# Weight staging, order of the first y, plain fp32 second layer and place of a tile table in an LRU-attention and routed-FFN kernel

**Profiler page.** The page is one execution under the profiler, slowest core; times in us unless marked ns, Lnnn a source line. Parts: engine busy times, 40 slices in busy tenths (PEclk is TensorE's granted clock), DMA queues, the critical chain, the costliest instruction groups (busy, mean ns, idle before and its releaser), DMA issues.

```text
span 323.8 us, 5178 instructions
## 1 busy us (share of the span) xinstructions
PE 282.2 (87%) x1277; PEld 212.4 (66%) x1277; DVE 251.0 (78%) x756; ACT 216.1 (67%) x482; POOL 220.5 (68%) x271
## 2 busy tenths in 40 slices
PE   8869987999999968598499999999999999999720
PEld 3425544555544636476299999999999999884200
DVE  3872852886896776899869999999999999975660
ACT  2535657357356353477369999999999999891580
POOL 6236564207877875787787888787777877785870
PEclk9979996999999987789969999999999999999985
DMA  2833434010110112216332332332332323751382
GB/s 57 251 97 96 131 90 141 0 32 30 46 50 33 41 54 71 75 40 218 118 100 74 93 89 69 90 96 80 99 86 80 98 74 100 275 230 33 89 260 65
DMA packets 27188, 31.17 MB, mean 96 GB/s; under 512 B 4632, under 2 KB 22560, under 8 KB 27160
## 3 DMA queue, kind: packets, MB, share of 16 engines
q1 hardware_dynamic: 22328, 20.89, 22.2%
q0 software_dynamic: 4832, 9.97, 9.2%
HBM read 16.99 MB, written 13.86 MB: 95 GB/s over the span
## 4 chain that ended last, share of the span: by engine, by line
PE 61%; DVE 12%; DMA 9%; issue 5%; POOL 4%; ACT 4%; SPq 2%; DVEq 1%; ACTq 0%; POOLq 0%
PE bank L1093 13%; PE bank L1095 13%; PE bank L1094 13%; PE bank L1136 5%; DMA late<-in_L_ffn_W_dram 5%; PE bank L1185 3%; PE bank L1209 3%; POOL fw L461 3%; PE bank L1158 2%; PE bank L1110 2%; DMA late<-slots_d 2%; PE bank L1122 1%; ACT fw L555 1%; PE bank L1116 1%; DMA work<-results_d 1%
## 5 line engine op out<-in xcount | busy, mean ns | idle before, releaser
L487 POOL DMA_INDIRECT results_d<-work,dest x87 | 97.9, 1126 | 26.4 <-issue 25.5
L481 POOL DMA_INDIRECT slots_d<-rows,slot_i x64 | 69.1, 1079 | 20.2 <-issue 19.6
L629 ACT ACTIVATE h<-bank,buse 128x384 f32<-128x384 f32 x116 | 67.8, 585 | 14.4 <-PE bank L1095 6.5
L983 DVE TENSOR_TENSOR h_l<-h,h_h 128x384 fp32r<-128x384 f32 x116 | 64.6, 556 | 5.7 <-ACT h_h L634 3.7
L1093 PE MATMUL bank<-h_h,wuse 128*128 128x384 f32 (+1 forms) x132 | 55.0, 417 | 2.8 <-DVE h_l L983 2.5
L1093 PE MATMUL bank<-xt_h,wuse 128*128 128x384 f32 x116 | 41.3, 356 | 6.9 <-DVE xt_l L969 3.8
L1094 PE MATMUL bank<-h_l,wuse 128*128 128x384 f32 (+1 forms) x132 | 46.5, 352 | 0.0
L1095 PE MATMUL bank<-h_h,wuse 128*128 128x384 f32 (+1 forms) x132 | 46.3, 351 | 0.0
L1136 PE MATMUL bank<-y,work 128*128 128x512 f32 x64 | 35.0, 659 | 7.0 <-ACT h L564 4.5
L946 DVE CAST wuse<-fw 128x1024 fp32r x58 | 39.7, 686 | 1.7 <-issue 1.7
L1095 PE MATMUL bank<-xt_h,wuse 128*128 128x384 f32 x116 | 40.8, 352 | 0.0
(11 more groups left out here) (218 smaller groups left out, 525.9 us busy)
## 6 DMA issues: line engine op xcount, KB each, us to landing
late<-slots_d SPq DMA_DIRECT2D x29, 195.0 KB
late<-in_L_ffn_W_dram SPq DMA_DIRECT2D x16, 256.0 KB, 2.7
work<-in_L_attn_x3d_dram SPq DMA_DIRECT2D x8, 256.0 KB, 3.4
rows<-results_d SPq DMA_DIRECT2D x4, 512.0 KB, 5.1
work<-results_d SPq DMA_DIRECT2D x4, 512.0 KB, 5.0
slots_d<-zeros SPq DMA_DIRECT2D x9, 195.0 KB, 4.9
results_d<-work,dest POOLq DMA_INDIRECT x87, 2.7
slots_d<-rows,slot_i POOLq DMA_INDIRECT x64, 2.3
```

Of the source, the lines that this page charges most:

```text
L481: pool.indirect_dma_start(out=slots_d, out_offset=bass.IndirectOffsetOnAxis(ap=slot_i[:, k, i:i + 1], axis=0), in_=rows[:, k, i, :], in_of ...
L487: pool.indirect_dma_start(out=results_d, out_offset=bass.IndirectOffsetOnAxis(ap=dest[:, SQ * g + q:SQ * g + q + 1], axis=0), in_=yo[:, g ...
L629: act.activation(h32[:, b % 2, 0:SLOTS], H_PS[b % 2][:, 0:SLOTS], ACT.Gelu, bias=buse[:, k, b:b + 1]).then_inc(sm["gelu_b"], 1)
L983: dve.tensor_tensor(ht_l[b], h32[:, b % 2, 0:SLOTS], ht_h[b].bitcast(F32), ALU.subtract).then_inc(sm["hbl_ready"], 1)
```

**Timings so far.**

| what | value |
|---|---|
| median of 3 runs (lowest to highest) | 325.16 us (324.37 to 331.17) |
| the profiled execution: time, span | 325.49 us, 323.8 us |
| PE, DVE, ACT, POOL busy in the span | 87%, 78%, 67%, 68% |
| 20 to 40 us: PE busy, granted clock | 19.13 of 20 us, 0.91 |
| 40 to 60 us: PE busy, granted clock | 17.03 of 20 us, 0.83 |
| 60 to 80 and 80 to 100 us: PE busy, clock | 19.67 and 19.67 of 20 us, 1.00 |
| 120 to 140 us: PE busy, clock | 15.33 of 20 us, 0.67 |
| 200 to 300 us: PE busy, clock | 98.59 of 100 us, 1.00 |
| ACT waiting for weight loads, 20 to 165 us | 11.7 us in 9 waits |
| POOL send-backs of results (87): busy, idle before | 97.9 us, 26.4 us (25.5 issue) |

**Computes.**

```python
# attention, x: (16, 256, 128), 32 complex states, hidden size 512
Bu = einsum('bld,nd->bln', x, gamma * (B_re + 1j * B_im))
states = scan(lam, Bu)                                   # along each sequence of 256
y = real(states @ (C_re + 1j * C_im).T) + x @ D_mat.T
a = x + sigmoid(res_logit) * (gelu_tanh(y @ W1) @ W2)
x1 = layernorm(x + a)
# FFN, 8 experts, the two best of each token
probs = softmax(x1 @ Wg); cw = weights of the top 2 of probs
out = layernorm(x1 + sum_e cw[e] * (gelu(x1 @ FW1[e] + fb1[e]) @ FW2[e] + fb2[e]))
```

**Modification.** Four edits. The staging area for the expert weights has three places of 256 KB in place of two; the third lies over a table that is used until `cs` is made, so the load of weight 2 waits for that. ScalarE copies the first y ahead of the high part of the third weight. The second attention layer multiplies all four blocks in plain fp32; before, blocks 0 and 1 were split in high and low fp32r parts and took three products each. The tile table of phase 1 is computed in the last chunk before the closing sum in place of after it. A VectorE operation that fills the decay table also reads another tensor, since its old one is now overwritten.

```diff
-SPLIT = 2
+STAGES = 3
...
-        fst = late[:, 2 * CHUNK:4 * CHUNK].rearrange("p (a h) -> p a h", a=2)
+        fst = late[:, (4 - STAGES) * CHUNK:4 * CHUNK].rearrange("p (a h) -> p a h", a=STAGES)
...
         def fw_stage(n):
-            return fst[:, n % 2, :]
+            return fst[:, (n + 1) % STAGES, :]
...
             def weights(n):
 
-                wait(sp, sm["fw_lo"], n - 1)
-                sp.dma_start(fw_stage_in(n), fw_src(n)).then_inc(fst_loaded[n % 2], 16)
-
-            for n in range(2):
+                if n == STAGES - 1:
+                    sp.wait_ge(sm["tables_ready"], 1)
+                    sp.wait_ge(sm["cs_ready"], 1)
+                wait(sp, sm["fw_lo"], n + 1 - STAGES)
+                sp.dma_start(fw_stage_in(n), fw_src(n)).then_inc(fst_loaded[n % STAGES], 16)
+
+            for n in range(STAGES - 1):
                 weights(n)
...
             for n in pieces(0):
-                weights(n + 2)
+                weights(n + STAGES - 1)
...
-                    if b < SPLIT:
-                        wait(act, sm["hl_ready"], SPLIT * (c - 1) + b + 1)
-                        act.activation(h32[:, b, :], H_PS[b % 2][:], ACT.Gelu_apprx_tanh).then_inc(sm["h_act"], 1)
-                        act.wait_ge(sm["h_act"], n + 1)
-                        wait(act, sm["z_ready"], n + 1 - HB)
-                        act.copy(h_h[:, b, :], h32[:, b, :]).then_inc(sm["hh_ready"], 1)
-                    else:
-                        wait(act, sm["z_ready"], n + 1 - HB)
-                        act.activation(h_fp[:, b - SPLIT, :], H_PS[b % 2][:], ACT.Gelu_apprx_tanh).then_inc(sm["h_act"], 1)
+                    wait(act, sm["z_ready"], n + 1 - HB)
+                    act.activation(h_fp[:, b, :], H_PS[b % 2][:], ACT.Gelu_apprx_tanh).then_inc(sm["h_act"], 1)
...
-            for n in pieces(0):
+            for n in pieces(0)[:2]:
                 weights_high(n)
             y_copy(0)
+            for n in pieces(0)[2:]:
+                weights_high(n)
             for c in range(NCH):
                 chunk(c)
...
-            def hidden_low(c, b):
-                dve.wait_ge(sm["hh_ready"], SPLIT * c + b + 1)
-                dve.tensor_tensor(h_l[:, b, :], h32[:, b, :], h_h[:, b, :].bitcast(F32), ALU.subtract).then_inc(sm["hl_ready"], 1)
...
-                hidden_low(c, 0)
-                hidden_low(c, 1)
...
+                if c == NCH - 1:
+                    route_tiles(1)
 
                 dve.wait_ge(sm["z_ready"], HB * (c + 1))
...
                 chunk(c)
-                if c >= NCH - 2:
-                    route_tiles(c + 2 - NCH)
+                if c == NCH - 2:
+                    route_tiles(0)
...
-                    if b < SPLIT:
-                        if c == 0 and b == 0:
-                            pe.wait_ge(sm["w_ready"], 1)
-                        pe.wait_ge(sm["hl_ready"], SPLIT * c + b + 1)
-                        products(Z_PS[:], w2_h[:, b * D:(b + 1) * D], w2_l[:, b * D:(b + 1) * D], h_h[:, b, :], h_l[:, b, :],
-                                 b == 0, b == HB - 1).then_inc(sm["z_ready"], 1)
-                    else:
-                        pe.wait_ge(sm["h_act"], HB * c + b + 1)
-                        mm(Z_PS[:], aw_st[:, 1, b * D:(b + 1) * D], h_fp[:, b - SPLIT, :], start=b == 0, stop=b == HB - 1).then_inc(sm["z_ready"], 1)
+                    pe.wait_ge(sm["h_act"], HB * c + b + 1)
+                    mm(Z_PS[:], aw_st[:, 1, b * D:(b + 1) * D], h_fp[:, b, :], start=b == 0, stop=b == HB - 1).then_inc(sm["z_ready"], 1)
```

More of the change, by code:

```diff
@@ L147, in build @@
         wuse = [sb(f"wuse{i}", [P, 4, H], F32R) for i in range(2)]
-        w2_h, w2_l = (wuse[1][:, n, :] for n in (2, 3))
         wg = sb("wg", [P, E])
         wgc = sb("wgc", [P, E])
-        fst = late[:, 2 * CHUNK:4 * CHUNK].rearrange("p (a h) -> p a h", a=2)
+        fst = late[:, (4 - STAGES) * CHUNK:4 * CHUNK].rearrange("p (a h) -> p a h", a=STAGES)
         fw = sb("fw", [P, E, 4 * H], F32R)
@@ L165, in build @@
         y32 = sb("y32", [P, CHUNK])
-        h32 = sb("h32", [P, 2, CHUNK])
-        h_fp = sb("h_fp", [P, HB - SPLIT, CHUNK])
-        h_h, h_l = sb("h_h", [P, HB, CHUNK], F32R), sb("h_l", [P, HB, CHUNK], F32R)
+        h32 = sb("h32", [P, 2, SLOTS])
+        h_fp = sb("h_fp", [P, HB, CHUNK])
+        h_h, h_l = sb("h_h", [P, HB, SLOTS], F32R), sb("h_l", [P, HB, SLOTS], F32R)
         rt = sb("rt", [P, CHUNK])
@@ L246, in build @@
             c_loaded res_loaded warm_ready exps_ready negnu_ready decay_ready om_ready gam_ready dve_link pool_link ones_ready sig_exp cs_ready
-            tables_ready cc_ready setup_t setup_sb w_ready wgm_ready wgc_ready fw_hi fw_lo
+            tables_ready cc_ready setup_t setup_sb wgm_ready wgc_ready fw_hi fw_lo
             xT_ready xt_sb bu_ready p_ready u_ready q_ready y_ready y_sb
-            pre_a h_act hh_ready hl_ready z_ready r_ready st_ready mv_ready ve_ready rstd_ready nmr_ready
+            pre_a h_act z_ready r_ready st_ready mv_ready ve_ready rstd_ready nmr_ready
             rt_ready row0_ready row1_ready lg_ready lg_sb
@@ L257, in build @@
         xr_loaded = [sem(f"xr_loaded{i}") for i in range(2)]
-        fst_loaded = [sem(f"fst_loaded{i}") for i in range(2)]
+        fst_loaded = [sem(f"fst_loaded{i}") for i in range(STAGES)]
         xb_loaded = [sem(f"xb_loaded{i}") for i in range(2)]
@@ L284, in fw_stage @@
         def fw_stage(n):
-            return fst[:, n % 2, :]
+            return fst[:, (n + 1) % STAGES, :]
         def fw_stage_in(n):
-            return fst[:, n % 2, :] if n < E else fst[:, n % 2, :].rearrange("p (c d) -> p c d", c=HB)
+            return fw_stage(n) if n < E else fw_stage(n).rearrange("p (c d) -> p c d", c=HB)
         def fw_dst(n, part):
@@ L346, in _ @@
             for n in pieces(0):
-                weights(n + 2)
+                weights(n + STAGES - 1)
             for c in range(NCH):
                 for n in pieces(c + 1):
-                    if n + 2 < NFW:
-                        weights(n + 2)
+                    if n + STAGES - 1 < NFW:
+                        weights(n + STAGES - 1)
                 if c + 4 < NCH:
@@ L457, in weights_low @@
             def weights_low(n):
-                pool.wait_ge(fst_loaded[n % 2], 16 * (n // 2 + 1))
+                pool.wait_ge(fst_loaded[n % STAGES], 16 * (n // STAGES + 1))
                 pool.wait_ge(sm["fw_hi"], n + 1)
@@ L552, in weights_high @@
             def weights_high(n):
-                act.wait_ge(fst_loaded[n % 2], 16 * (n // 2 + 1))
+                act.wait_ge(fst_loaded[n % STAGES], 16 * (n // STAGES + 1))
                 act.copy(fw_dst(n, 0), fw_stage(n)).then_inc(sm["fw_hi"], 1)
@@ L707, in _ @@
             dve.wait_ge(sm["decay_ready"], 1)
-            link(dve.tensor_scalar(rdec[:, :, :], ph2[:, :, :], 0.0, decay[:, 0:1], ALU.mult, ALU.add))
+            dve.wait_ge(sm["warm_ready"], 1)
+            link(dve.tensor_scalar(rdec[:, :, :], rt[:, :].rearrange("p (a s) -> p a s", a=2), 0.0, decay[:, 0:1], ALU.mult, ALU.add))
             link(dve.memset(rdec[:, :, 0:1], 0.0))
@@ L918, in _ @@
             turn_back(0)
[L920 to L923, removed]
             dve.wait_ge(sm["sig_exp"], 1)
```

**Estimate beforehand.** Expert weights bound the first 60 us, then TensorE is full and GpSimd is the second limit. Gains of 7.5 - 1.5 + 1 = 7 us, plus little of the table's 4.1, gave 318.2 us, range 314.0 to 323.0.

**Effect.** The kernel now needs 3.2% less time.

The kernel after took 315.55 us (median of 4 runs, 313.30 to 319.96) beside 325.71 us before (median of 4). The ratio is 0.968, with a 95% interval of 0.959 to 0.977: about 10 us less. In five later rounds on another chip it was 0.982 (0.973 to 0.990). In kernels that are alike up to there, the opening of chunk 3 and the norm of chunk 6 repeat within 0.1 us, the first send-back within 0.9 us (162.09 to 162.95).

A forecast was written before the change was run, and what follows sets the result against it.

The forecast's parts named there:

- The weights hold up the first three chunks, and the edits gain 7.5 us by chunk 3: First 60 us: expert weights, not TensorE, delay attention chunks; earlier y and 11.5 to 12 us chunks gain 7.5 us.
- Putting y first gives 2 us: Start of chunk 0: copying the first y before the third weight's cast starts the chunk about 2 us earlier.
- Plain fp32 costs 0.35 us a chunk, 1.5 us over chunks 3 to 6: Second attention layer, TensorE full: plain blocks add 0.35 us a chunk, giving back about 1.5 us over chunks 3 to 6.
- The statistics of chunk 6 gain 1 us beside that: Chunk 6: casts and subtractions removed from ScalarE and VectorE bring its statistics about 1 us earlier.
- The table's 4.1 us come off the path, but little of it reaches the end: Between closing sum and next statistics: nearly all 4.1 us leaves that path, but little moves the end because GpSimd limits.
- GpSimd is the second limit, and the end moves with the statistics of chunk 6: GpSimd's 87 send-backs leave 0.9 us non-issue idle, so the end moves by what chunk 6's statistics gain, 7 us.
- The reading that GpSimd waits for nothing after those statistics: GpSimd's send-backs: it last waited 3.07 us, for chunk 6's statistics; afterwards only 0.9 us idle is not issue.
- The other side, weights bound by transfers: Weights stay transfer-bound, TensorE at half clock: early gain 1 us, products cost 3, table gain lost; 327 us, slower chance 0.03.

The follow-up runs named there:

- the last experiment: Kernel after with last tile's sends before the first final norm, first tile table in chunk 5, first tile's weights picked in chunk 7: 316.78 us, ratio 0.979.

**Why the prediction was right, and which terms were mis-sized.**

The prediction was 318.2 us with a range of 314 to 323; measured were 315.55 us. The cause of the gain is the staging of the expert weights in the first 50 us. With the third stage alone in the kernel before, the time was 315.38 us (ratio 0.977, interval 0.965 to 0.990), while plain fp32 alone and the order of y alone came out at ratios of 0.998 and 0.997; with all four edits but the third stage the ratio was 0.989. In the traces the third stage alone brought GpSimd's norm of chunk 6, with which its long chain of transfers begins, 9.99 us earlier, of 11.17 us with all four edits.

The sum forecast was 7 us. The first comparison gave about 10 us and five later rounds about 6 us (ratio 0.982), since executions of the kernel before differ: both that were traced (325.49 and 325.89 us) have a stretch at half clock in the third chunk, and on other chips shorter ones of 319.71 to 324.39 us occurred, of which no trace is kept. The forecast of 7 us knew nothing of this; that it lies between the two results is luck. The terms are judged by the traces.

- *The weights hold up the first three chunks, and the edits gain 7.5 us by chunk 3.* The mechanism was right, the size too small: chunk 3 opened 10.7 us earlier (59.63 to 48.93). This is the term that was off most. The forecast took 2 us for the first y and got 2.6; it took 11.5 to 12 us for each chunk (three of these are 4 to 5.5 us less than 40.0), and chunk 0 took only 7.8 (11.2 before), as the first chunk has no logits and transposes of a chunk before it. Chunks 1 and 2 took 12.0 us, as forecast. The 10.7 us are 2.6 of the first y, 3.4 of chunk 0, 1.3 of chunk 1 and 3.4 of chunk 2. Most of the last is half clock: before, TensorE waited 2.43 us for a gelu in chunk 2, and the granted clock was 0.69 from 48 to 56 us; after, it was 1.00.
- *Putting y first gives 2 us.* Not as an edit beside the others. With the order undone and the rest kept, the first y was copied at 17.20 us (17.07) and the time was 313.72 us. The third stage alone gives the same 2.5 us, because the third weight's load no longer waits for GpSimd to free a place. Alone in the kernel before, the order did bring the first y to 17.15 us.
- *Plain fp32 costs 0.35 us a chunk, 1.5 us over chunks 3 to 6.* One of the four chunks grew as forecast, from 11.70 to 12.02 us; the others did not (13.00 and 13.05, 13.02 and 13.04, 11.64 and 11.68 us). In the first of these the second pair of first-layer blocks took 2.27 us before and 1.98 after, and in the last all four took 3.98 and 3.69. That fits a wait of TensorE for gelus behind ScalarE's casts, which the plain layer takes away, but no row names it. The lead shrank only from 10.70 to 10.27 us, so the cost was 0.4 us. What the plain layer gives back was missing from the sum: with the split products put back, chunks 0 and 1 took 1.3 and 1.0 us longer and the norm of chunk 6 came 2.3 us later.
- *The statistics of chunk 6 gain 1 us beside that.* They did: the lead rose from 10.27 us at the opening of chunk 7 to 11.17 us at the norm, and with the split products put back these 0.9 us were gone.
- *The table's 4.1 us come off the path, but little of it reaches the end.* The second half held: with the table put back behind the closing sum, GpSimd's first send-back came 0.9 us later, which is about what that start varies by, and the time went from 315.55 to 315.98 us. The first half was too large: the FFN's first matmul moved by 1.78 us, because TensorE's logits and transposes stand behind the closing sum whether the table does or not.
- *GpSimd is the second limit, and the end moves with the statistics of chunk 6.* It has no slack. With 24 fills of 0.58 us, 13.9 us together, put between its sends, the median rose from 316.62 to 330.78 us, 14.2 us. A shift of chunk 6's norm came through to the end: 11.17 us there, 11.77 at the last send of tile 27, 10.7 at the end, where one matmul at half clock took back 0.95 us. But TensorE is full beside it: it is busy for 119.64 of the 120 us from 160 to 280 us, and the chain that ended last in the kernel after runs from about 133 to 248 us through TensorE's tile matmuls. Whether relieving GpSimd alone would shorten the kernel isn't shown. The reading that GpSimd waits for nothing after those statistics was nearly right: it waited 0.7 us more for VectorE and 0.9 us for ScalarE.
- *The other side, weights bound by transfers:* three stages cut ScalarE's waits for loads from 16.7 to 4.2 us, so the transfers had room.

What stays open: how the gain is shared among the edits. The stage times of the single edits (6 to 7 us at chunk 3 for plain fp32 or for the order alone, 10.2 for the third stage) add up to far more than the whole, since each is read against the same stretch at half clock; and by their times plain fp32 alone and the order alone gain nothing (ratios 0.998 and 0.997, each within about 1%). That the shorter executions of the kernel before lack that stretch is likely by their spans, but not shown.

**What to carry to other kernels.**

When a staged buffer passes through several engines (here load, cast, subtraction, free), see who waits for a free place before anything else: 34.7 us of such waits at the loader and 16.7 us at the caster said more than the busy shares, and one more place gave nearly the whole gain. Look for an engine whose idle time is all "issue": GpSimd, at 68% busy, was full for 170 us, and 13.9 us of work added to it lengthened the kernel by 14.2. Before a gain is read from a pair of traces, see where the traced executions lie among the others: the two of the kernel before, at 325.5 and 325.9 us, lie above all 19 runs of it that counted in later rounds, and the traces show 10.7 us where the last rounds gave about 6. And look at the order at the end of a full engine: sending the last tile's results before an unrelated norm gave 2 to 3 us more (312.03 us, span 310.1 against 313.1 and 312.3 in two looks at the kernel after).

**What the runs showed of the hardware.**

- A wait of 2.43 us on TensorE, one matmul and a second wait of 0.54 us were followed by about 6 us at half clock (a fp32 matmul pair of 2.08 us in place of 1.12). It came at the same place in both traces of the kernel before, and in no trace of a kernel with one of the edits. A 2.33 us wait in chunk 5 did the same in the last experiment. A short wait can cost twice.
- A plain fp32 matmul of 512 columns held TensorE for 0.86 us and three split products for about 0.70 (1.39 for six), so in TensorE time the split saves a fifth while it costs a cast of 0.62 us and a subtraction of 0.69. The Trainium skill (FP8 and Floating Point Precision, TensorE Precision Notes) counts four passes for true fp32. The traces agree: 0.86 us against 0.23 from one fp32r product to the next is 3.7 times.
- An indirect transfer of 128 rows held GpSimd for 0.96 us at the least and 1.13 on average, with 0.30 us of issue before nearly each, and none overlapped another: 87 of them were 125 us.
